# Row group or column tile as the inner loop of the convolution and score products

## Chip, cores and metric

One NeuronCore of a Trainium2 chip. The metric is the device time of one execution in microseconds (us), from the program's start to its end.

## The reference

The input `feature` is 8 images of 256 channels and 160 x 160 pixels, float32. Batch norm (bn) is folded into scale and bias everywhere.

```python
q = prelu(bn(conv1x1(feature, q_w)));  k = prelu(bn(conv1x1(feature, k_w)))
val = prelu(bn(conv1x1(feature, v_w)))                   # 32 channels each
att = softmax(qr @ kr)               # for each image column w: 160 x 160 over rows
for w, d in ((d1_w, 1), (d2_w, 3), (d3_w, 5)):
    t = relu(bn(dconv(val, w, d)))   # 3 x 3, dilation d, 32 -> 32 channels
    branches.append(att @ t)
res = concatenate(branches) ...      # 96 channels
out = prelu(bn(conv1x1(res, o_w)) + feature)
```

## The kernel before, in words

The 160 image columns are cut into four groups g = 0 to 3 of 40 columns. Group g of q, k and v lies on SBUF partitions 32g to 32g+31, its 32 channels one to a partition. A product that contracts over one group's 32 channels therefore uses one of TensorE's four row groups. Within a group, four neighbouring image columns j = 0 to 3 form a batch, and the result of column j goes to PSUM partitions 32j to 32j+31, so j selects one of four column tiles. A product (g, j) uses the 32 x 32 tile (row group g, column tile j) of the 128 x 128 array, and its result goes to bank `at + g`.

All operands are float32, and each `pe.matmul` becomes two weight loads and two matmuls in the trace: 17280 products of the convolution are 34560 pairs of LDWEIGHTS and MATMUL.

TensorE's stages, by line of the kernel:

- `qkv_unit` (L320): three 1x1 convolutions of the input; 128 contracted rows, 32 output columns, the column tile changes from product to product.
- `scores` (L331): one batch's products of q and k, 160 moving columns each, in two halves of 48 and 32 products (3 and 2 blocks `a` of 32 query rows, times 16 tiles).
- `conv` (L344): one dilation for two batches at once, 320 moving columns; 9 taps times 16 tiles are 144 products, and the taps accumulate in PSUM.
- `attend` (L356): attention times t; 32 contracted rows and 96 output columns. Here the inner loop runs over j, and the operands of j lie on partitions 32j to 32j+31, so the row group changes from product to product.
- `project` (L368): the last 1x1 convolution; 32 contracted rows and 128 output columns, the row group changes from product to product.

Two sets of four PSUM banks (X and Y) are taken in turn by every call of these functions. ScalarE and VectorE empty a set while TensorE fills the other. The order of calls is written out by hand in `image`, with waits on semaphores between them: for each t, `attend`, `scores`, `attend`, `scores`, then one or two `conv`, and in later images two to four `project` calls. The first three images (LEAD) have no `project` calls; the next five (LATE) carry those of finished images along; those of the last three images run by themselves at the end. Behind `scores` follow the row maximum on VectorE (L581), the exponentials on ScalarE (L699), the reciprocal (L588), the scaling on GpSimd (L271) and the transposition on VectorE (L596). Behind `conv` follows the eviction with relu on ScalarE (L707). Each call raises one semaphore, at its last product.

The loops around the change:

```python
for a, q in enumerate(qs):           # scores
    for g in range(G):
        for j in range(BATCH):
...
for tap in range(9):                 # conv
    for g in range(G):
        for j in range(BATCH):
```

Of the kernel before, what the change touches and what calls it, by code (L numbers as in the profile page):

```python
# [15 lines left out]
G = 4  # L16
# [16 lines left out]
BATCH = 4  # L33
# [22 lines left out]
def build(nc, x, wqkv_d, wconv_d, wout_d, bn_row, bn_col, alpha, out):  # L56
# [7 lines left out]
    with ExitStack() as ctx:  # L64
# [236 lines left out]
        def _(pe):  # L301
# [22 lines left out]
            def scores(n, half, at):  # L324
                pe.sem_inc(begun, 1)
                qs = (range(H1), range(H1, NN))[half]
                for a, q in enumerate(qs):
                    for g in range(G):
                        for j in range(BATCH):
                            w = BATCH * n + j  # L330
                            mm = pe.matmul(ps[IC * j:IC * j + IC, at + g, H * a:H * a + H],  # L331
                                           q_img[IC * g:IC * g + IC, w, IC * q:IC * q + IC],
                                           k_img[IC * g:IC * g + IC, w, :], start=True, stop=True)
                mm.then_inc(s_done, 1)

            def conv(u, d, at):
                pe.sem_inc(begun, 1)
                for tap in range(9):
                    kh, kw = tap // 3, tap % 3
                    row = PAD + (kh - 1) * DIL[d]  # L340
                    for g in range(G):
                        for j in range(BATCH):
                            col = 2 * BATCH * u + j + PAD + (kw - 1) * DIL[d]
                            mm = pe.matmul(ps[IC * j:IC * j + IC, at + g, 0:2 * H],  # L344
                                           wconv[IC * g:IC * g + IC, 9 * d + tap, :],
                                           v_img[IC * g:IC * g + IC, col:col + BATCH + 1:BATCH, row:row + H],
                                           start=(tap == 0), stop=(tap == 8))
                mm.then_inc(conv_done, 1)
# [23 lines left out]
            def image(b, k=None):  # L372
# [24 lines left out]
                pe.wait_ge(kept, (b + 1) * (4 * UNITS))  # L397
                pe.wait_ge(k_signed, (b + 1) * UNITS)
                scores(0, 0, next_set())
                pe.wait_ge(v_ready, b * 2 + 2)  # L400
                conv(0, 0, next_set())
                scores_evicted(0, 0)
                scores(0, 1, next_set())
                conv_evicted(0, 0)
                conv(0, 1, next_set())
                scores_evicted(0, 1)
                conv(0, 2, next_set())

                for t in range(NBAT):
# [19 lines left out]
                    if n < NBAT:  # L429
                        if t == 0:  # L430
                            conv_evicted(0, 2)
                        elif k is not None:
                            project_evicted(s0 - 1)
                        else:
                            conv_evicted(before, 1 if odd else 2)
                        scores(n, 0, next_set())
# [367 lines left out]
```

## Time and profile before

| | us |
|---|---|
| median of 3 runs | 4375.47 |
| lowest and highest run | 4375.22, 4397.48 |
| profiled execution, its own time | 4376.46 |
| span of the profile (first to last instruction) | 4374.7 |
| PE (matmul) busy, 78592 instructions | 3278.8 (75%) |
| PEld (weight load) busy, 78592 instructions | 2099.4 (48%) |
| DVE / ACT / POOL busy | 2096.2 / 1236.9 / 1524.5 |
| mean granted TensorE clock, as a share of full speed | 0.866 |

PE is TensorE's matmul stream, PEld its weight loads, DVE VectorE, ACT ScalarE, POOL GpSimd. Busy time is the union of the instructions of a group, so that 16 matmuls at a time count once; the mean duration is of one instruction. The ends of matmuls are modelled. "issue" as a releaser means that the engine waited for nothing that the profile shows.

### The profile page before, as it was taken

Reading aid. Unit: us, or ns where it says so; the run is one execution under the profiler, and the core shown is the slowest. Engines: PE = TensorE matmul, PEld = TensorE weight load, DVE = VectorE, ACT = ScalarE, POOL = GpSimd, SP = SyncE. Lnnn points to the kernel's source line nnn. Section 1 sums busy time; section 2 is a strip of 40 time slices with the busy share of each in tenths; the row PEclk is TensorE's granted clock in tenths of the full one; section 3 lists DMA queues with packets and bytes.
Section 4 is the critical chain, followed back from the end, with each engine's and each line's share of the span. In section 5 each row is a group of like instructions: output and inputs, shape, how many; then the busy total and the mean of one; then the engine's idle time right before and its main releaser. Section 6 shows DMA issues by size and latency. Waiting matters only on the chain.

```text
span 4374.7 us, 175003 instructions
## 1 busy us (share of the span) xinstructions
PE 3278.8 (75%) x78592; PEld 2099.4 (48%) x78592; DVE 2096.2 (48%) x3114; ACT 1236.9 (28%) x3989; POOL 1524.5 (35%) x838
## 2 busy tenths in 40 slices
PE   6787887888778777877668786788758887465765
PEld 4665655665554444554345443564435644222222
DVE  5333433533445454354544445444444444476877
ACT  3443344344333222332223322332213323100000
POOL 3221222222224342243423334233342334355656
PEclk9888998998998888887888887898879888787888
DMA  8114411711645559365693656935669356699999
GB/s 288 32 40 139 144 40 44 247 40 40 225 124 162 173 167 306 104 180 155 179 302 104 180 163 186 306 103 155 176 189 294 105 161 182 187 345 329 367 320 330
DMA packets 350805, 799.65 MB, mean 183 GB/s; under 512 B 187488, under 2 KB 188000, under 8 KB 350048
## 3 DMA queue, kind: packets, MB, share of 16 engines
q1 hardware_dynamic: 297824, 631.07, 47.1%
q10 hardware_dynamic: 52224, 157.32, 10.9%
q8 instruction: 617, 10.11, 1.0%
q14 instruction: 140, 1.15, 0.1%
HBM read 499.94 MB, written 288.36 MB: 180 GB/s over the span
## 4 chain that ended last, share of the span: by engine, by line
issue 66%; POOL 33%; POOLq 0%; DVE 0%; DMA 0%; SPq 0%; ACT 0%; DVEq 0%
POOL ring L276 15%; POOL prob L271 10%; POOL k_img L262 4%; POOL k_img L276 4%; POOLq L268 0%; POOLq L275 0%; DVE q_img L517 0%; DMA alphas<-alpha 0%; POOLq L258 0%; DVE q_img L518 0%; DVE wconv_sb L544 0%; DVE wout_sb L546 0%; DVE wqkv_sb L540 0%; DVE wconv_sb L545 0%; SPq L168 0%
## 5 line engine op out<-in xcount | busy, mean ns | idle before, releaser
L344 PE MATMUL ps<-v_img,wconv_sb 32*32 32x320 f32 x34560 | 1038.6, 511 | 158.9 <-issue 146.3
L276 POOL TENSOR_TENSOR ring<-ring,rbuf 128x1600 f32<-128x1600 f32 x208 | 686.5, 3300 | 1042.9 <-DVE rbuf L612 1042.9
L368 PE MATMUL ps<-zc,wout_sb 32*128 32x400 f32 x4992 | 741.6, 744 | 281.9 <-DMA zc<-attended 227.4
L344 PEld LDWEIGHTS ps<-v_img,wconv_sb 32*32 32x32 f32 x34560 | 681.1, 112 | 483.7 <-issue 366.2
L271 POOL TENSOR_TENSOR prob<-prob,rden 128x960 f32<-128x960 f32 (+1 forms) x320 | 485.3, 1523 | 1102.0 <-DVE rden L588 1101.7
L607 DVE SCALAR_TENSOR_TENSOR ring<-ps,colbias,ring 128x400 f32<-128x400 f32 x832 | 469.0, 625 | 735.4 <-PE ps L368 602.6
L320 PE MATMUL ps<-ring,wqkv_sb 128*32 128x200 f32 (+1 forms) x12288 | 599.6, 354 | 178.4 <-DMA ring<-x 96.6
L699 ACT ACTIVATE prob<-ps,nmax 128x160 f32<-128x160 f32 x1600 | 604.6, 411 | 418.8 <-DVE nmax L581 362.5
L368 PEld LDWEIGHTS ps<-zc,wout_sb 32*128 32x128 f32 x4992 | 291.7, 216 | 702.8 <-issue 594.5
L320 PEld LDWEIGHTS ps<-ring,wqkv_sb 128*32 128x32 f32 x12288 | 422.1, 110 | 356.8 <-issue 110.5
L581 DVE TENSOR_REDUCE nmax<-ps 128x6 f32<-128x960 f32 (+1 forms) x320 | 301.9, 985 | 591.6 <-PE ps L331 591.4
L356 PE MATMUL ps<-probT,t_buf 32*96 32x160 f32 x12800 | 509.1, 307 | 71.5 <-ACT t_buf L707 34.0
L356 PEld LDWEIGHTS ps<-probT,t_buf 32*96 32x96 f32 x12800 | 467.0, 164 | 146.0 <-issue 101.5
L331 PE MATMUL ps<-k_img,q_img 32*32 32x160 f32 x12800 | 271.2, 356 | 335.0 <-ACT prob L699 276.1
L715 ACT ACTIVATE o_buf<-ps 96x1280 f32<-96x1280 f32 x160 | 199.2, 1245 | 777.8 <-PE ps L356 721.9
L707 ACT ACTIVATE t_buf<-ps,colbias 128x640 f32<-128x640 f32 x240 | 177.5, 790 | 784.2 <-PE ps L344 784.2
L688 ACT ACTIVATE probT<-ps,leakbias,alphas 128x400 f32<-128x400 f32 (+1 forms) x384 | 245.8, 709 | 538.5 <-PE ps L320 538.5
L262 POOL TENSOR_TENSOR k_img<-k_img,sign 128x200 f32<-128x200 f32 x256 | 168.2, 682 | 605.7 <-DVE k_img L562 605.7
L331 PEld LDWEIGHTS ps<-k_img,q_img 32*32 32x32 f32 x12800 | 177.1, 113 | 401.2 <-issue 376.9
L596 DVE STREAM_TRANSPOSE probT<-prob 128x480 f32<-128x480 f32 (+1 forms) x640 | 331.8, 566 | 70.6 <-POOL prob L271 70.1
L699 ACT ACTIVATION_READ_ACCUMULATOR prob<-ps,nmax 128x1 f32 x1600 | 358.1, 224 | 0.0
L612 DVE TENSOR_SCALAR rbuf<-ring,unleak 128x1600 f32<-128x1600 f32 x208 | 341.4, 1641 | 8.1
(41 smaller groups left out, 1127.1 us busy)
## 6 DMA issues: line engine op xcount, KB each, us to landing
ring<-x SPq DMA_DIRECT2D x464, 800.0 KB, 5.6
out<-ring SPq DMA_DIRECT2D x160, 800.0 KB, 6.8
attended<-o_buf ACTq DMA_DIRECT2D x480, 160.0 KB, 3.3
zc<-attended SPq DMA_DIRECT2D x104, 600.0 KB, 12.9
k_img<-x SPq DMA_DIRECT2D x48, 800.0 KB, 15.1
out<-ring ACTq DMA_DIRECT2D x48, 800.0 KB, 7.5
out<-k_img ACTq DMA_DIRECT2D x48, 800.0 KB, 7.9
q_img<-attended SPq DMA_DIRECT2D x24, 600.0 KB, 15.1
```

The source lines that it names most:

```text
L262: ins = pool.tensor_tensor(part, part, sign[:, 3:4].unsqueeze(2).to_broadcast([128, WG, NN]), ALU.mult)
L271: pool.tensor_tensor(p, p, scale.unsqueeze(3).to_broadcast([128, 2, z, H]), ALU.mult).then_inc(norm_done, 1)
L276: pool.tensor_tensor(z, z, rbuf[:, s % 2], ALU.add).then_inc(z_done, 1)
L320: mm = pe.matmul(ps[IC * g:IC * g + IC, at + w, sl * R5 * wide:(sl + 1) * R5 * wide], wqkv[:, t, w, :], pixels, start=(t == 0), stop=(t == ...
L331: mm = pe.matmul(ps[IC * j:IC * j + IC, at + g, H * a:H * a + H], q_img[IC * g:IC * g + IC, w, IC * q:IC * q + IC], k_img[IC * g:IC * g + ...
L344: mm = pe.matmul(ps[IC * j:IC * j + IC, at + g, 0:2 * H], wconv[IC * g:IC * g + IC, 9 * d + tap, :], v_img[IC * g:IC * g + IC, col:col + B ...
L356: mm = pe.matmul(ps[0:NB, at + j, H * gg:H * gg + H], t_buf[IC * j:IC * j + IC, buf, g, n].rearrange("p d f -> p (d f)"), probT[IC * j:IC ...
L368: mm = pe.matmul(ps[:, at + g, 0:ROWS * WG], wout[IC * g:IC * g + IC, c, 128 * f:128 * f + 128], pixels, start=(c == 0), stop=(c == 2))
L596: dve.transpose(probT[:, g, :, IC * H1 * half:IC * (H1 * half + z)].rearrange("p n (q i) -> p q n i", i=IC), probs[half][:, g, :, :].rearr ...
L607: dve.scalar_tensor_tensor(out=part, in0=ps[:, at + g, 0:ROWS * WG].rearrange("p (w h) -> p h w", h=ROWS), scalar=colbias[:, 6 + f:7 + f], ...
L612: dve.tensor_scalar(rbuf[:, s % 2], z_ring[i], 0.0, unleak[:, 3:4], ALU.min, ALU.mult).then_inc(r_ready, 1)
L699: ins = act.activation(probs[half][:, g, a, :], ps[:, at + g, H * a:H * a + H], ACT.Exp, bias=nmax[:, g, q:q + 1], accum_out=den[:, g, q:q ...
```

## The change

The two innermost loops change places in `scores` and in `conv`. Nothing else differs: the same products go to the same tiles, banks and partitions, in the same number, with the same waits and the same semaphore at the last product, which is (g = 3, j = 3) in both orders.

```diff
                 qs = (range(H1), range(H1, NN))[half]
                 for a, q in enumerate(qs):
-                    for g in range(G):
-                        for j in range(BATCH):
+                    for j in range(BATCH):
+                        for g in range(G):
                             w = BATCH * n + j
                             mm = pe.matmul(ps[IC * j:IC * j + IC, at + g, H * a:H * a + H],
                                            q_img[IC * g:IC * g + IC, w, IC * q:IC * q + IC],
...
                 for tap in range(9):
                     kh, kw = tap // 3, tap % 3
                     row = PAD + (kh - 1) * DIL[d]
-                    for g in range(G):
-                        for j in range(BATCH):
+                    for j in range(BATCH):
+                        for g in range(G):
                             col = 2 * BATCH * u + j + PAD + (kw - 1) * DIL[d]
                             mm = pe.matmul(ps[IC * j:IC * j + IC, at + g, 0:2 * H],
                                            wconv[IC * g:IC * g + IC, 9 * d + tap, :],
```

## Rows read from the trace of the kernel before

**Rows 1.** The page: span and busy time of each engine.

```profile
span 4374.7 us, 175003 instructions
PE 3278.8 (75%) x78592; PEld 2099.4 (48%) x78592; DVE 2096.2 (48%) x3114; ACT 1236.9 (28%) x3989; POOL 1524.5 (35%) x838
```

**Rows 2.** Busy time by stretch: an early image, a later one, the end.

```profile
core 0: us, PE busy (x) PEld busy (x) DVE busy (x) ACT busy (x) POOL busy (x), PEclk, DMA share, GB/s
480.00:850.00 370.00, 297.43 (x9056) 223.29 (x9056) 134.93 (x228) 155.00 (x499) 81.71 (x72) 0.89 0.33 102
...
2180.00:2660.00 480.00, 375.81 (x9372) 244.62 (x9368) 224.33 (x343) 142.72 (x455) 162.09 (x95) 0.86 0.60 183
...
3740.00:4375.00 635.00, 384.96 (x2720) 143.66 (x2720) 439.90 (x534) 10.60 (x41) 362.37 (x108) 0.82 0.98 320
```

**Rows 3.** Groups by line: busy us, mean ns of one, idle before, releaser.

```profile
L344 PE MATMUL ps<-v_img,wconv_sb 32*32 32x320 f32 x34560 | 1038.6, 511 | 158.9 <-issue 146.3
...
L344 PEld LDWEIGHTS ps<-v_img,wconv_sb 32*32 32x32 f32 x34560 | 681.1, 112 | 483.7 <-issue 366.2
...
L320 PEld LDWEIGHTS ps<-ring,wqkv_sb 128*32 128x32 f32 x12288 | 422.1, 110 | 356.8 <-issue 110.5
...
L356 PEld LDWEIGHTS ps<-probT,t_buf 32*96 32x96 f32 x12800 | 467.0, 164 | 146.0 <-issue 101.5
L331 PE MATMUL ps<-k_img,q_img 32*32 32x160 f32 x12800 | 271.2, 356 | 335.0 <-ACT prob L699 276.1
...
L331 PEld LDWEIGHTS ps<-k_img,q_img 32*32 32x32 f32 x12800 | 177.1, 113 | 401.2 <-issue 376.9
```

**Rows 4.** Waits: who waited for whom, us in total, times, longest.

```profile
ACT t_buf L707 <- PE ps L344: 784.2, 120, 13.2
...
DVE nmax L581 <- PE ps L331: 591.4, 130, 19.8
...
PE ps L331 <- ACT prob L699: 276.1, 72, 5.3
```

**Rows 5.** Timeline of the weight loads in an early image: start, us, idle before.

```profile
643.02 2.60 PEld L344 LDWEIGHTS ps<-v_img,wconv_sb 32*32 32x32 f32 x128 [0.45 <-issue]
647.04 2.60 PEld L344 LDWEIGHTS ps<-v_img,wconv_sb 32*32 32x32 f32 x128 [1.43 <-issue]
```

**Rows 6.** The page: DMA packets of the instruction queue.

```profile
q8 instruction: 617, 10.11, 1.0%
```

**Rows 7.** Timelines of PE and PEld, later image: one convolution call, one score call.

```profile
2962.64 6.87 PE L344 MATMUL ps<-v_img,wconv_sb 32*32 32x320 f32 x288
2969.43 6.74 PE L368 MATMUL ps<-zc,wout_sb 32*128 32x400 f32 x48
...
2978.82 1.65 PE L331 MATMUL ps<-k_img,q_img 32*32 32x160 f32 x96
...
2962.63 0.40 PEld L344 LDWEIGHTS ps<-v_img,wconv_sb 32*32 32x32 f32 x33 [1.04 <-issue]
2963.20 3.50 PEld L344 LDWEIGHTS ps<-v_img,wconv_sb 32*32 32x32 f32 x159 [0.17 <-issue]
```

**Rows 8.** Durations of one matmul of L344 and of L331, ns.

```profile
L344 PE MATMUL ps<-v_img,wconv_sb x34560: 424/449/739, 112.6 to 3724.1; 32*32 32x320 f32 x200
...
L331 PE MATMUL ps<-k_img,q_img x12800: 291/316/472, 110.7 to 3745.3; 32*32 32x160 f32 x197
```

**Rows 9.** The first us of that convolution call, cut fine, L344 alone.

```profile
core 0: us, PE busy (x) PEld busy (x), PEclk, DMA share, GB/s
2962.63:2962.77 0.14, 0.14 (x16) 0.14 (x31) 1.00 0.00 0
2962.77:2962.93 0.16, 0.16 (x16) 0.11 (x25) 1.00 0.00 0
2962.93:2963.06 0.13, 0.13 (x32) 0.10 (x1) 1.00 0.00 0
2963.06:2963.20 0.14, 0.14 (x32) 0.00 (x0) 1.00 0.00 0
```

## The prediction

> **What bounds the kernel now.** I read the page first. TensorE is the busiest engine with 3278.8 us of 4374.7, and VectorE, the next, has 2096.2 [rows 1]. Cut by stretch, an early image (no projection beside it) has PE busy for 297 of 370 us, a later one for 376 of 480; only the end, where projections run alone, belongs to DMA (share 0.98) and VectorE [rows 2]. The end has none of the changed products, so the change acts where PE is the bound.
>
> The groups by line say how much is touched. The convolution (L344) keeps PE busy for 1038.6 us and leaves it idle for 158.9 before its matmuls; the scores (L331) have 271.2 busy [rows 3]. The waits say who stands behind them: ScalarE waits 784.2 us for the convolution, VectorE 591.4 us for the scores, and PE itself waits 276.1 us for the exponentials before the next scores [rows 4]. So a gain or a loss in either stage would be passed on; nothing off PE's path hides it.
>
> What sets the pace inside these stages? Two things, and the reader should see both.
>
> First, instructions arrive in blocks. In the early image 128 loads run in 2.60 us, then nothing for 1.43 us, and the next 128 begin 4.02 us after the first ones (647.04 - 643.02) [rows 5]. The instruction queue moved 617 packets of 10.11 MB together [rows 6]: 16.4 KB each. TensorE has 2 x 78592 = 157184 instructions; 10.11 MB over these are 64 bytes each, so a packet holds about 256 of them, which are the 128 pairs. In such a stretch a pair costs 4.02 us / 128 = 31.4 ns, whatever the array could do, and a call of 288 pairs 9.05 us. The mean call costs (1038.6 + 158.9) / 120 = 9.98 us [rows 3], so most calls go at this pace or below it, some of them at a lowered clock (0.89 and 0.86 on average [rows 2]).
>
> Second, where a slow projection has let the blocks run ahead, a whole call of 288 pairs takes 6.79 us until the next stage starts (2969.43 - 2962.64), that is 23.6 ns a pair; a score call of 96 pairs takes 1.65 us, 17.2 ns a pair [rows 7]. The shortest matmuls of 320 and of 160 columns take 424 and 291 ns [rows 8]: 133 ns for 160 columns, hence 267 ns of streaming for 320 and some 158 ns besides. With all 16 tiles streaming without a break, a call would take 288 x 267 / 16 = 4.81 us plus 0.16. So free calls lose 1.9 us each. The fine cut shows where: 31 loads and 16 matmuls are under way within the first 0.14 us, then only one load starts until 2963.20 [rows 9], and the first burst is 33 loads [rows 7]. That is one tap, 16 tiles with two loads each, and one more. The array is given **all sixteen tiles at once**; the next tap then waits for matmuls of this one to end, not for a neighbour in the loop.
>
> **The change, part by part.**
>
> Removed and added: no instruction. Both orders have the same 17280 products in the convolution and 6400 in the scores, two pairs each, the same tiles, banks, waits and blocks of instructions. No DMA and no other queue moves.
>
> Moved: inside each set of 16 products, 14 change places; the first (0, 0) and the last (3, 3), which carries the semaphore, stay. The set still covers each tile once, and a tile comes back after 16 products in both orders. Matmuls in progress at a time, from the groups: 34560 x 511 ns / 1038.6 us = 17.0 in the convolution and 12800 x 356 ns / 271.2 us = 16.8 in the scores [rows 3]. These counts hold the 158 ns behind the streaming too, so they are not shares of the array, but they show that sixteen products are open under the old order already. I cost this part at 0.
>
> The step from row group to row group at every product, in 32 x 32 tiles, is what the trace of before doesn't show. The nearest rows lie on both sides of it. The loads of L356 change the row group from product to product and cover three column tiles; the loads of L320 stay on all 128 rows and change the column tile. In progress at a time: 12800 x 164 ns / 467.0 us = 4.5 for L356, 12288 x 110 ns / 422.1 us = 3.2 for L320, and 34560 x 112 ns / 681.1 us = 5.7 for L344 [rows 3]. Loads overlap when rows change and when columns change. Gain at most: every call reaches 4.97 us, 1.9 us x 120 = 228 us, and every score pair 8.3 ns (133 / 16) instead of 17.2, 8.9 ns x 12800 = 114 us. Loss at most, if the loads of one column tile went one after the other (worked out below): 196 us. Between these I take 0, since the two kinds of step that the trace has give the same picture.
>
> Edges: a call's start and its hand-over to the next stage may shift by one product. At 2 x 31.4 ns for 120 convolution calls and 34 ns (1.65 us / 48) for 160 score calls that is 7.5 + 5.5 = 13 us either way; I take 0.
>
> What is costed at nothing is covered thus: in the calls at the pace of the instruction blocks, anything between the array's 23.6 ns and 31.4 ns a pair is hidden. In the free calls nothing hides it.
>
> **Sum.** 4376.5 (the profiled execution's own time, 1.0 above the median) + 0 = 4376.5, against the median **4375.5 us**, which I forecast.
>
> **The rivals.**
>
> *Faster: neighbours in one row group hold each other up.* If a load had to wait for the matmuls of its own row group, the old order, with eight pairs in a row in one group, would be the worst and the new one the best. The lost 1.9 us of a free call would come back. At the block pace nothing comes back, and the mean call lies above that pace, so I count a quarter: 228 / 4 + 114 / 4 = 85 us, **4290 us**. For it: free calls do lose time. Against it: 31 loads are under way within 0.14 us, when each row group already has matmuls running [rows 9], and the loads of L320, all in one set of rows, overlap 3.2 deep [rows 3]. The Trainium skill ("TensorE: Matmul & The Clock Gate", section on packing small matmuls by row and column tiling) states this rule: weight loads overlap with running matmuls only when the row group differs. By it the change should gain up to the full 342 us where instructions are there in time; this trace does not agree, with those 3.2 and the 31 loads.
>
> *Slower: loads into one column tile go one after the other.* The new order sends eight loads in a row to the same column tile. A load of 96 columns takes 164 ns, one of 32 columns 112 [rows 3], so 64 more columns cost 52 ns and 32 columns 26 ns. If these 26 ns excluded each other, a pair would cost 26 ns instead of 23.6 in free convolution calls and 17.2 in scores: 2.4 x 34560 = 83 us and 8.8 x 12800 = 113 us at most. At the block pace of 31.4 ns the convolution's part is hidden; a quarter of it and all of the scores', which VectorE waits for, make 134 us, **4510 us**. It decides from 17.2 ns a load on in the scores and from 23.6 in the convolution. Against it: L356's loads cover the same three column tiles four times in a row and overlap 4.5 deep [rows 3].
>
> *The change does nothing that the array can see*, since the products of one set are open together: that is the forecast itself.
>
> **How the numbers follow.** Forecast 0.82, the faster rival 0.10, the slower one 0.08. The range is the forecast with its 13 us of edges, 4362 to 4389; it leaves out the two rivals, which hold 0.18. Half a per cent, 21.9 us, is about what a measurement of this kernel can tell from no change; so the chances are the same three numbers.
>
> **What would show it right or wrong.** Right: L344 and L331 keep their busy times (1039 and 271 us) and means, a free call stays near 6.8 us, the early image still shows 128 loads every 4.0 us. Faster rival: free calls come down towards 5 us and the stops for instructions grow by part of it. Slower rival: the weight loads of L331 grow beyond 177 us busy, and VectorE's wait for the scores beyond 591. Wrong altogether would be a change in the granted clock, which the sum does not have.

## The result and the profile after

The changed kernel takes 4356.8 us (median of 20 executions, 4338.73 to 4368.8), the kernel before beside it 4380.78 (20, 4365.9 to 4397.66). The ratio is 0.9945, 95% interval 0.9932 to 0.9957: **0.55% faster**, a small gain, but one clear of noise. The forecast was no change, 4375.5 us, and the range 4362 to 4389 does not hold the time. (Its base, the median of three executions, lies 5 us below that of twenty.)

The page of the changed kernel, to be read beside [rows 1]:

```profile
span 4342.8 us, 175003 instructions
PE 3235.6 (75%) x78592; PEld 2056.4 (47%) x78592; DVE 2098.8 (48%) x3114; ACT 1234.4 (28%) x3989; POOL 1524.4 (35%) x838
```

The span of this profile is 31.9 us shorter (4374.7 - 4342.8). PE is busy 43.2 us less, so its idle time grew by 11.3. The other engines do what they did before. Which stages became shorter shows in the groups by line, beside [rows 3]:

```profile
L344 PE MATMUL ps<-v_img,wconv_sb 32*32 32x320 f32 x34560 | 1013.0, 496 | 171.9 <-issue 156.2
...
L344 PEld LDWEIGHTS ps<-v_img,wconv_sb 32*32 32x32 f32 x34560 | 659.5, 110 | 492.6 <-issue 370.9
...
L356 PE MATMUL ps<-probT,t_buf 32*96 32x160 f32 x12800 | 493.5, 300 | 72.9 <-ACT t_buf L707 33.9
...
L331 PE MATMUL ps<-k_img,q_img 32*32 32x160 f32 x12800 | 271.3, 354 | 328.5 <-ACT prob L699 269.1
...
L331 PEld LDWEIGHTS ps<-k_img,q_img 32*32 32x32 f32 x12800 | 176.0, 112 | 395.4 <-issue 371.3
```

The attention's row of the kernel before, which the prediction did not use:

```profile
L356 PE MATMUL ps<-probT,t_buf 32*96 32x160 f32 x12800 | 509.1, 307 | 71.5 <-ACT t_buf L707 34.0
```

The convolution's busy time fell by 25.6 us, and its idle time rose by 13.0, of which 9.9 are "issue". The scores, which were changed as well, stayed (271.2 to 271.3). The attention, **whose code was not touched**, fell by 15.6 us, with the mean matmul going from 307 to 300 ns. A stage that gets faster without being edited points to what all stages share: the granted clock. The mean over the span went from 0.866 to 0.881. (How much of this other profiles repeat is said further below.)

Now the pace at full clock. These are the timelines of a free convolution call of the changed kernel, to be read beside [rows 7] (start, us, instructions, idle before):

```profile
2938.38 6.88 PE L344 MATMUL ps<-v_img,wconv_sb 32*32 32x320 f32 x288
2945.19 5.18 PE L368 MATMUL ps<-zc,wout_sb 32*128 32x400 f32 x36
...
2938.38 0.40 PEld L344 LDWEIGHTS ps<-v_img,wconv_sb 32*32 32x32 f32 x33 [1.04 <-issue]
2938.95 3.50 PEld L344 LDWEIGHTS ps<-v_img,wconv_sb 32*32 32x32 f32 x159 [0.17 <-issue]
```

6.88 us against 6.87, and the same first burst of 33 loads in 0.40 us, the same gap of 0.17, the same 159 loads in 3.50 us. The shortest and the median matmul are the same too, beside [rows 8]:

```profile
L344 PE MATMUL ps<-v_img,wconv_sb x34560: 424/449/738, 113.8 to 3697.5; 32*32 32x320 f32 x200
...
L331 PE MATMUL ps<-k_img,q_img x12800: 291/316/472, 111.7 to 3717.6; 32*32 32x160 f32 x197
```

A free call is one call. So take every stretch of 32 pairs of the convolution (one tap) over which the clock kept one level, from the start of a matmul to the start of the 32nd behind it. At 2.4 GHz its median is 731 ns before and 733 after, at 1.2 GHz 1271 and 1272 ns, over 4373 to 23600 stretches each.

So the array does not see the order, at either clock. What differs is how often the clock falls. The same place of the second image in both kernels, the matmuls behind the pause for the exponentials. Before:

```profile
662.77 1.45 PE L331 MATMUL ps<-k_img,q_img 32*32 32x160 f32 x64 [2.87 <-ACT prob L699]
663.86 10.33 PE L344 MATMUL ps<-v_img,wconv_sb 32*32 32x320 f32 x288
675.83 4.62 PE L356 MATMUL ps<-probT,t_buf 32*96 32x160 f32 x80 [1.64 <-ACT t_buf L707]
680.38 1.65 PE L331 MATMUL ps<-k_img,q_img 32*32 32x160 f32 x96
```

After:

```profile
650.57 1.65 PE L331 MATMUL ps<-k_img,q_img 32*32 32x160 f32 x59 [3.22 <-ACT prob L699]
...
651.85 9.24 PE L344 MATMUL ps<-v_img,wconv_sb 32*32 32x320 f32 x287
662.73 2.99 PE L356 MATMUL ps<-probT,t_buf 32*96 32x160 f32 x80 [1.64 <-ACT t_buf L707]
```

Both have the pause before the scores, then one call of the convolution, then a pause of 1.64 us for its eviction, then 80 matmuls of the attention. These 80 take 4.62 us before and 2.99 after. The granted clock of these stretches (PEclk, the third column from the end; the columns are those of [rows 2]), first before (the end of the scores, the convolution, the attention):

```profile
662.70:663.80 1.10, 1.03 (x64) 0.80 (x64) 0.15 (x1) 1.01 (x1) 0.87 (x1) 0.78 0.00 0
663.86:674.20 10.34, 10.29 (x309) 6.49 (x288) 5.75 (x12) 3.12 (x16) 3.37 (x3) 0.70 0.20 52
675.83:680.40 4.57, 4.57 (x84) 4.19 (x84) 0.00 (x0) 0.00 (x0) 0.00 (x0) 0.63 0.02 4
```

And after:

```profile
650.60:651.70 1.10, 1.10 (x56) 0.94 (x64) 0.05 (x1) 0.91 (x1) 0.97 (x1) 0.50 0.08 15
651.75:661.30 9.55, 9.34 (x319) 5.83 (x288) 5.87 (x12) 3.28 (x17) 3.25 (x3) 0.77 0.22 55
662.90:666.00 3.10, 3.10 (x113) 2.82 (x110) 0.00 (x0) 0.14 (x1) 0.00 (x0) 1.00 0.02 5
```

Before, the clock falls again behind the convolution, and three quarters of the attention's stretch run at 1.2 GHz (0.63 is a mixture of 0.5 and 1.0). After, the same pause of 1.64 us behind the same 288 pairs leaves it at 2.4 GHz. One such place proves nothing, but each trace has 20 like it, where the attention waits for the eviction of a convolution (us in total, times, longest; the kernel before):

```profile
PE ps L356 <- ACT t_buf L707: 34.0, 20, 1.8
```

In the kernel before, 10 of these 20 attention calls run at 1.2 GHz for more than half of their time; in the changed kernel none does. The count of such calls is given for the experiments below as "low-clock attention calls". The experiments ask whether it is the order that decides it.

### The profile page after: what moved, and what is told of

Same layout as the page of the kernel before. It is cut to its first block, busy times and chain, and to the rows that moved or that the text cites. A ratio compares the mean times of both kernels' runs of the same rounds, so it can differ in the third digit from the quotient of the medians.

```text
span 4342.8 us, 175003 instructions
## 1 busy us (share of the span) xinstructions
PE 3235.6 (75%) x78592; PEld 2056.4 (47%) x78592; DVE 2098.8 (48%) x3114; ACT 1234.4 (28%) x3989; POOL 1524.4 (35%) x838
## 4 chain that ended last, share of the span: by engine, by line
issue 65%; POOL 33%; POOLq 0%; DVE 0%; DMA 0%; SPq 0%; ACT 0%; DVEq 0%
POOL ring L276 15%; POOL prob L271 10%; POOL k_img L262 4%; POOL k_img L276 4%; POOLq L268 0%; POOLq L275 0%; DVE q_img L517 0%; POOLq L258 0%; DMA alphas<-alpha 0%; DVE q_img L518 0%; DVE wconv_sb L544 0%; DVE wout_sb L546 0%; DVE wqkv_sb L540 0%; DVE wconv_sb L545 0%; SPq L168 0%
## 5 line engine op out<-in xcount | busy, mean ns | idle before, releaser
L344 PE MATMUL ps<-v_img,wconv_sb 32*32 32x320 f32 x34560 | 1013.0, 496 | 171.9 <-issue 156.2
L344 PEld LDWEIGHTS ps<-v_img,wconv_sb 32*32 32x32 f32 x34560 | 659.5, 110 | 492.6 <-issue 370.9
L368 PEld LDWEIGHTS ps<-zc,wout_sb 32*128 32x128 f32 x4992 | 287.5, 214 | 697.3 <-issue 591.4
L581 DVE TENSOR_REDUCE nmax<-ps 128x6 f32<-128x960 f32 (+1 forms) x320 | 302.0, 985 | 563.6 <-PE ps L331 563.4
L356 PE MATMUL ps<-probT,t_buf 32*96 32x160 f32 x12800 | 493.5, 300 | 72.9 <-ACT t_buf L707 33.9
L356 PEld LDWEIGHTS ps<-probT,t_buf 32*96 32x96 f32 x12800 | 451.5, 160 | 148.8 <-issue 105.1
L331 PE MATMUL ps<-k_img,q_img 32*32 32x160 f32 x12800 | 271.3, 354 | 328.5 <-ACT prob L699 269.1
L331 PEld LDWEIGHTS ps<-k_img,q_img 32*32 32x32 f32 x12800 | 176.0, 112 | 395.4 <-issue 371.3
## 6 DMA issues: line engine op xcount, KB each, us to landing
q_img<-attended SPq DMA_DIRECT2D x24, 600.0 KB, 15.7
```

The lines of the kernel that those rows point to most:

```text
L344: mm = pe.matmul(ps[IC * j:IC * j + IC, at + g, 0:2 * H], wconv[IC * g:IC * g + IC, 9 * d + tap, :], v_img[IC * g:IC * g + IC, col:col + B ...
L356: mm = pe.matmul(ps[0:NB, at + j, H * gg:H * gg + H], t_buf[IC * j:IC * j + IC, buf, g, n].rearrange("p d f -> p (d f)"), probT[IC * j:IC ...
L368: mm = pe.matmul(ps[:, at + g, 0:ROWS * WG], wout[IC * g:IC * g + IC, c, 128 * f:128 * f + 128], pixels, start=(c == 0), stop=(c == 2))
```

## The experiments

Theory C (clock): at a given clock no pair is faster, but with the new order the granted clock comes back earlier and falls less often. Rival P (pace): neighbours in one row group hold each other up. Rival A (accident): any other order or small shift moves the pauses against the clock. The ratios are to runs of the kernel before on the same chip, with 95% intervals; "clock" is the mean granted clock over the span, averaged over the executions of a kernel, with their range.

**Control: the kernel before once more.** No edit.

> The kernel before, once more, to have the granted clock of many of its executions beside that of the changed one. In one profile of each the granted clock was 0.866 before and 0.881 after. Theory C (clock: the new order makes no pair faster, but the granted clock comes back earlier behind a pause): ratio 1.000, clock 0.862 to 0.870 in nearly every execution, all below the 0.875 to 0.883 of the changed kernel. Rival P (pace: neighbours in one row group hold each other up): ratio 1.000, and the clock overlaps with that of the changed kernel. Rival A (accident: any small shift of the order moves the phase of the pauses): ratio 1.000, clocks scattered over both ranges.

Measured: ratio 0.9996 (0.9979 to 1.0013), clock 0.868 in 12 executions (0.866 to 0.872). The 23 executions of the kernel before beside it have 0.867 (0.863 to 0.870), the 20 of the changed kernel 0.879 (0.875 to 0.883). The ranges do not touch: the clock belongs to the order, not to the execution. That speaks against the scattered clocks of rival A. It has 11 low-clock attention calls. Its two stages, as the base for the profiles below:

```profile
L344 PE MATMUL ps<-v_img,wconv_sb 32*32 32x320 f32 x34560 | 1031.8, 508 | 155.3 <-issue 142.3 <-ACT o_buf L715 7.7 <-ACT t_buf L707 3.9
...
L356 PE MATMUL ps<-probT,t_buf 32*96 32x160 f32 x12800 | 511.0, 308 | 69.6 <-ACT t_buf L707 33.9 <-DVE probT L596 22.4 <-DVE ring L607 7.8
```

**The convolution alone.**

```diff
                 for tap in range(9):
...
-                    for g in range(G):
-                        for j in range(BATCH):
+                    for j in range(BATCH):
+                        for g in range(G):
```

> Only the convolution's loops are exchanged, the scores keep the old order. Theory C: the convolution follows the long pause before the second half of the scores and is what TensorE does while the clock comes back, so most of the gain is here: ratio 0.996 to 0.9955, clock 0.875 to 0.880. Rival P: the convolution has 34560 of 47360 changed pairs: ratio 0.996 too, but with the clock of before, 0.866, and shorter calls at full clock (below 6.7 us for a free one). Rival A: anything from 0.995 to 1.005.

Measured: ratio 0.9946 (0.9926 to 0.9966), clock 0.879 in 6 executions (0.876 to 0.883). The whole gain is here, with the whole rise of the clock, which by rival P would have stayed where it was. The untouched attention is shortened again (494.5 us busy against 511.0, 1 low-clock attention call). The convolution is busy for 12.3 us less than in the control, but 24.3 us more of idle time stand before it:

```profile
L344 PE MATMUL ps<-v_img,wconv_sb 32*32 32x320 f32 x34560 | 1019.5, 499 | 179.6 <-issue 164.6 <-ACT o_buf L715 11.0 <-ACT t_buf L707 3.1
...
L356 PE MATMUL ps<-probT,t_buf 32*96 32x160 f32 x12800 | 494.5, 301 | 71.4 <-ACT t_buf L707 34.0 <-DVE probT L596 22.4 <-DVE ring L607 8.2
```

**The scores alone.**

```diff
                 for a, q in enumerate(qs):
-                    for g in range(G):
-                        for j in range(BATCH):
+                    for j in range(BATCH):
+                        for g in range(G):
```

> Only the scores' loops are exchanged, the convolution keeps the old order. Theory C: the second half of the scores runs only 1.1 us behind the pause, so little: ratio 0.998 to 0.9995, clock 0.867 to 0.871. Rival P: 12800 of 47360 changed pairs, ratio 0.9985, clock 0.866. Rival A: anything from 0.995 to 1.005. The gains of this and of the convolution alone should add to 0.0055 by theory C and by rival P, and need not by rival A.

Measured: ratio 0.9991 (0.9975 to 1.0008), clock 0.869 in 12 executions (0.865 to 0.875). No difference can be told. The attention's mean matmul takes 308 ns in its profile, as under the old order, with 10 low-clock attention calls. The convolution, whose order is the old one here, is busy for 9.7 us less than in the control, with 16.1 us more of idle time. So a lower busy time of the convolution in one profile is no sign of the new order; the attention's is.

```profile
L344 PE MATMUL ps<-v_img,wconv_sb 32*32 32x320 f32 x34560 | 1022.1, 501 | 171.4 <-issue 155.8 <-ACT o_buf L715 10.5 <-ACT t_buf L707 3.5
...
L356 PE MATMUL ps<-probT,t_buf 32*96 32x160 f32 x12800 | 510.3, 308 | 70.2 <-ACT t_buf L707 34.0 <-DVE probT L596 22.4 <-DVE ring L607 7.2
```

**Diagonal: row group and column tile both change at every product.**

```diff
-                    for g in range(G):
-                        for j in range(BATCH):
+                    for r in range(G):
+                        for g in range(G):
+                            j = (g + r) % BATCH
```

(in both stages)

> Both stages, but each product changes the row group and the column tile as well: (g, j = g + r modulo 4). Theory C, if what counts for the clock is that the row group changes from product to product: ratio 0.994 to 0.995 and clock 0.876 to 0.883, as in the changed kernel. If what counts is that the column tile stays the same for four products: ratio 1.000, clock 0.866. Rival P: 0.9945 with the clock of before. Rival A: anything from 0.995 to 1.005.

Measured: ratio 0.9949 (0.993 to 0.9968), clock 0.880 in 6 executions (0.876 to 0.885). The attention is busy for 497.8 us, with 2 low-clock attention calls. So whether the column tile changes plays no part; what is common to this order and the change is the row group that changes at every product. The PSUM bank changes with it (the result of group g goes to bank `at + g`), here and in every other run, so none of them separates the two.

**Two row groups in turn.**

```diff
-                    for g in range(G):
+                    for h in (0, 1):
                         for j in range(BATCH):
+                            for g in (2 * h, 2 * h + 1):
```

(in both stages)

> A dose between old and new: two row groups take turns over eight products (g = 0, 1, 0, 1, ...), then the other two. [...] If any change of row group at the next product is enough: ratio 0.9945, clock 0.878. If all four groups have to take turns: ratio 1.000, clock 0.867.

Measured: ratio 0.998 (0.9965 to 0.9994), clock 0.874 in 12 executions (0.869 to 0.878), 4 low-clock attention calls. All lie between old and new. It is a matter of degree: two groups in turn give over half of the clock's rise (0.008 of 0.012) and over a third of the gain (0.002 of 0.0055).

**Other places, same groups.** As many products of each sixteen change places as in the change (twelve; the fourteen of the prediction were a miscount), but four in a row still share a row group.

```diff
-                    for g in range(G):
-                        for j in range(BATCH):
+                    for g in (0, 2, 1, 3):
+                        for j in (0, 2, 1, 3):
```

(in both stages)

> As many products change places as in the change, but four products in a row still share a row group: groups and columns both in the order 0, 2, 1, 3. Theory C (the granted clock comes back earlier if all row groups are kept at work): ratio 1.000 within 0.002, clock 0.864 to 0.870 as in the kernel before. Rival A (any other order shifts the pauses): off by 0.003 or more either way, or a clock outside that range.

Measured: ratio 0.9999 (0.9984 to 1.0014), clock 0.867 in 12 executions (0.864 to 0.872), 8 low-clock attention calls. Its convolution and attention are those of the kernel before, 1038.6 and 509.1 us busy there:

```profile
L344 PE MATMUL ps<-v_img,wconv_sb 32*32 32x320 f32 x34560 | 1037.9, 511 | 161.6 <-issue 148.5 <-ACT o_buf L715 7.9 <-ACT t_buf L707 4.6
...
L356 PE MATMUL ps<-probT,t_buf 32*96 32x160 f32 x12800 | 506.7, 306 | 70.8 <-ACT t_buf L707 34.0 <-DVE probT L596 22.6 <-DVE ring L607 7.3
```

This new order by itself does nothing, which speaks against rival A.

**The pause filled with work.** Ten products over the whole array, whose results nobody reads, behind the second half of the attention, so that TensorE is busy in the pause before the second half of the scores; once with the old order and once with the new.

```diff
+                for i in range(10 if half == 1 and t + 1 < NBAT else 0):
+                    mm = pe.matmul(ps[:, at + i % BATCH, 2 * H:3 * H], wout[:, 0, 0:128],
+                                   k_img[:, i, :], start=True, stop=True)
                 mm.then_inc(att_done, 1)
```

> Old order, with work that the output doesn't need: behind the products of the second half of the attention, TensorE computes ten full-array products of 160 columns into columns that nobody reads, so that the pause before the second half of the scores (276 us in 72 waits) is mostly filled. Theory C: the clock doesn't fall in that pause, so the granted clock rises to 0.90 or more and the convolution behind it runs at full clock; 9461 of its pairs ran at the lowered clock at 42 ns instead of 29: up to 120 us back, less some 45 us for 20 more pairs of instructions in 72 places: ratio 0.975 to 0.995. Rival P: the clock is not the point, the added work costs 0 to 45 us: ratio 1.000 to 1.010.

Measured: ratio 1.0084 (1.0062 to 1.0107), clock 0.898 in 6 executions (0.894 to 0.901). The clock rose about as theory C had it (0.90 or more), but the time went the other way and lies in the range that was put down for rival P. Its groups by line, to be read against the control's, whose values stand in the text below:

```profile
L344 PE MATMUL ps<-v_img,wconv_sb 32*32 32x320 f32 x34560 | 982.5, 478 | 200.1 <-issue 182.1 <-ACT o_buf L717 9.8 <-ACT t_buf L709 6.4
L370 PE MATMUL ps<-zc,wout_sb 32*128 32x400 f32 x4992 | 740.5, 742 | 323.2 <-DMA zc<-attended 264.6 <-DVE ring L609 37.6 <-DVE k_img L609 10.1
...
L331 PE MATMUL ps<-k_img,q_img 32*32 32x160 f32 x12800 | 243.2, 316 | 132.8 <-ACT prob L701 73.7 <-POOL k_img L262 44.4 <-DVE ring L609 12.3
L360 PE MATMUL ps<-k_img,wout_sb 128*128 128x160 f32 x1440 | 214.8, 304 | 0.0
```

The control has 1031.8 us busy and 142.3 of "issue" for the convolution, 271.9 idle before the projection, 272.3 of waiting for the exponentials and 269.3 busy for the scores. So the added products (214.8 us, L360) take the place of a wait that shrank by 198.6 (272.3 - 73.7): net 16 us lost. The clock gives 49 us in the convolution and 26 in the scores, which rival P does not have. But 40 us come back as "issue" (182.1 - 142.3) and 51 as waits before the projection (323.2 - 271.9). These rows add up to 32 of the 42 us between the two profiles. My sum had 45 us for the instructions and nothing for the projection's operands, which come no earlier.

> New order with the same ten products. Theory C: with the pause filled the order has little left to win: the ratio to the kernel before lies within 0.002 of that of the old order with the same filling, and the granted clocks of the two within 0.005. Rival P: the new order stays 0.0055 ahead of the old one whatever the pause does.

Measured: ratio 1.0035 (1.0014 to 1.0057), clock 0.909 in 12 executions (0.904 to 0.915). The two kernels with the filling are 0.0049 apart in time and 0.0115 in clock; I had expected under 0.002 and 0.005. The filling didn't take the clock's differences away. It went into the pause before the scores, and the difference lies in the pause behind the convolution: the old order with the filling still has 11 low-clock attention calls, the new one 2, and its attention is busy for 494.7 us against 507.4. That is 12.7 of the 15.7 us between the two profiles. Since both distances stayed, the ratios of this pair do not separate theory C from rival P; the equal pace of 32 pairs at either clock does.

> New order with six such products instead of ten, 1.6 us of work at full clock instead of 2.7, in a pause of 3.8 us on average. Theory C: the pause that is left is longer, so the clock is between that of the changed kernel (0.879) and that with ten; time between the two as well. If the added instructions cost more than the clock gives: faster than with ten.

Measured: ratio 0.995 (0.9927 to 0.9973), clock 0.904 in 7 executions (0.901 to 0.907). About the time of the change itself, at a clock that is 0.025 higher, with 3 low-clock attention calls.

**Three products in the pause, new and old order.** The edit above with 3 in place of 10.

> New order with three added products in the pause instead of ten or six. With ten the clock was 0.909 and the ratio 1.0035, with six 0.904 and 0.995. If the added instructions are the cost and the clock the gain, three cost 0.3 of ten: ratio 0.992 to 0.995, clock 0.890 to 0.900. If the time doesn't follow the clock at all: the ratio stays at that of the changed kernel, 0.9945.

> Old order with the same three products. With ten, the old order stayed 0.0049 behind the new one and its clock 0.012 below. Theory C: again behind by 0.003 to 0.006 with a clock lower by 0.008 to 0.013. Rival P: behind by 0.0055, whatever the clocks are.

Measured: new order 0.9957 (0.9933 to 0.9982), clock 0.892 in 10 executions (0.887 to 0.897); old order 0.9996 (0.9977 to 1.0016), clock 0.878 in 12 executions (0.874 to 0.881). They are 0.0039 apart with clocks 0.014 apart, again both. The new order's ratio is a little above the 0.992 to 0.995 that was expected. And a warning: the old order with three products has the mean clock of the changed kernel (0.878 and 0.879) without its gain. Its scores are busy for 253.7 us (269.3 in the control), but its convolution takes 25 us more, busy and idle together, and its attention 18, mostly as "issue"; it keeps 10 low-clock attention calls. The new order with three has 7, so it does not keep the clock up whatever the pauses are:

```profile
L344 PE MATMUL ps<-v_img,wconv_sb 32*32 32x320 f32 x34560 | 1028.1, 498 | 184.1 <-issue 173.2 <-ACT t_buf L709 6.4 <-ACT o_buf L717 2.7
...
L356 PE MATMUL ps<-probT,t_buf 32*96 32x160 f32 x12800 | 516.3, 309 | 82.6 <-ACT t_buf L709 34.6 <-DVE probT L598 22.5 <-issue 18.0
```

**The mean clock over a span is no price**; what counts is which stage has the clock, and whether its instructions and operands are there in time.

**The changed kernel once more**, beside the last three.

> The changed kernel once more, beside the three others on the same chip: ratio 0.993 to 0.996, clock 0.875 to 0.884. Theory C and rival P give the same here; rival A would allow another ratio on another chip or day.

Measured: ratio 0.993 (0.9908 to 0.9953), clock 0.881 in 6 executions (0.876 to 0.886), no low-clock attention call. No version here is clearly faster than the change: the convolution alone, the diagonal, six added products and the change itself have overlapping intervals.

## Why the prediction was wrong

*What bounds the kernel* stood: PE's path carries the time, and the end, where projections run alone, has no part in it.

*Moved, costed at 0: right for the pace.* A free call takes 6.88 us instead of 6.87, with the same bursts. The prediction's reading, that the array is given all sixteen tiles at once and so does not care which comes first, is what the trace of after shows. (Twelve products change places, not fourteen; the sum does not use the number.) *The step from row group to row group, costed at 0*, also holds at both clocks: 32 pairs take 731 and 733 ns at 2.4 GHz, 1271 and 1272 at 1.2. *Edges*, 13 us either way: none seen in the free call.

*The two rivals' mechanisms fell.* Faster, by loads that wait for their own row group: a free call would have come down towards 5 us. The Trainium skill ("TensorE: Matmul & The Clock Gate", section on packing small matmuls by row and column tiling) states that loads overlap running matmuls only when the row group differs. That would have given the right sign here, but by luck. This trace does not agree with it: in the free call of the changed kernel, 282 of the 288 loads start while a matmul of their own row group runs (in the kernel before 107), by the order of the loops and with the modelled ends, and the call takes as long. The prediction's own argument against this rival was weaker than it says: of the 31 loads of [rows 9], the 16 matmuls that started beside them belong to row groups 0 and 1, not to each group, and only some of the first loads met matmuls of their own group. Slower, by loads into one column tile: the scores' loads keep 176.0 us busy (177.1 before), and VectorE's wait for the scores fell from 591.4 to 563.4 us.

*The step that failed is the sum's silence about the clock.* The prediction noted the clocks of 0.89 and 0.86 by stretch, used them only to say why a mean call is slow, and took them as given. Its last line named a change in the granted clock as what would make it wrong altogether, and gave it no rival, no price and no chance. The runs show in its place that the order moves the clock (0.867 to 0.879), with a gain of 24 us between the medians. In the two profiles that term measures 41 us of busy time (25.6 in the convolution, 15.6 in the attention), of which some 13 come back as idle time before the convolution, mostly "issue": the blocks of instructions, which the prediction had right at about 4.0 us per 128 pairs, take part of it. That fits the paces: at 1.2 GHz a pair costs the array 39.7 ns (1271 / 32), more than the 31.4 of the blocks, at 2.4 GHz 22.8, less. The busy and idle changes of PE add up to the span: -43.2 + 11.3 = -31.9 us, somewhat more than the 24 us between the medians.

Other profiles repeat only one part of this. With the new order in the convolution (the change twice, the convolution alone, the diagonal) the attention takes 565.5 to 566.9 us, busy and idle together; with the old order (the kernel before, the control, the scores alone, other places) 577.5 to 580.6. It runs for 12 to 23 us at 1.2 GHz in the first four and for 44 to 51 in the others. For the convolution the same sums overlap: 1184.9 to 1199.1 and 1187.1 to 1199.5 us. So some 14 of the 24 us lie in a stage that was not edited, and where the rest lies these profiles do not tell.

The prediction also held half a per cent to be about what a measurement can tell from no change. The interval of the ratio is 0.0025 wide, so a gain of 0.55% could be told.

*What the experiments show and what they don't.* Shown: the gain comes with the convolution's order (0.9946 alone); it comes with the row group changing at every product, whatever the column tile does (0.9949); half a rotation gives less (0.998); reordering without it gives nothing (0.9999). In each of these the granted clock goes along, 0.879, 0.880, 0.874 and 0.867, and so does an untouched stage, the attention, with 1, 2, 4 and 8 low-clock calls of 20. Not shown: why the clock follows the order. Nor is it shown that the row group is what counts and not the PSUM bank, which changed with it in every run.

## What to carry to other kernels

An order of products that is neutral for the array's pace can still move the granted clock; in a kernel with pauses of some us, row groups (and their PSUM banks) that take turns at every product kept it up better here. When a stage changes its time without an edit, look at the granted clock by stretch before looking for a wait. Raising the clock with idle work is not free: in the run with ten added products, the convolution at its higher clock had 40 us more of "issue", and TensorE waited 51 us more before the projection.

## What was not expected of the hardware

Sixteen 32 x 32 products at a time, same tiles, same count, same pace: with row groups in turn the clock was 0.875 to 0.886 in 26 executions, with four products in a row in each group 0.861 to 0.872 in 86 (the control and the kernel before beside all experiments). The pause behind a convolution call, 1.64 us in the place shown, was followed by an attention mostly at 1.2 GHz in 10 of 20 places in the one and in none in the other. And a kernel at a clock of 0.898 was slower by 0.84% than one at 0.866.
